# Twenty-six steps of an eight-core two-layer transformer kernel given to another engine, with all instruction orders rewritten

**Trace summary.** How to read it: one execution, slowest core, us unless ns; L and a number is a source line. 1 busy time by engine, 2 the same in 40 slices (tenths; PEclk the granted TensorE clock), 3 DMA queues, 4 the chain that set the end, 5 groups by cost and what they waited for, 6 DMA issues and landing times.

```text
span 308.0 us, 7026 instructions; the slowest of 8 cores (303.0 to 308.0 us)
## 1 busy us (share of the span) xinstructions
PE 239.4 (78%) x2766; PEld 187.9 (61%) x2766; DVE 231.5 (75%) x475; ACT 214.1 (70%) x317; POOL 131.3 (43%) x172
## 2 busy tenths in 40 slices
PE   0042578778869999987699896999983799999985
PEld 0022454645445778765377785787963587889874
DVE  2599997987997578579969874999996935987211
ACT  0239885784324743269688895999998989999901
POOL 2039019549202840447883751864407090325000
PEclk9999975799996999999969997999997879999999
DMA  6999995015610424544100071450000081000000
GB/s 163 310 330 320 243 245 173 2 33 106 157 52 0 101 37 139 138 139 107 36 0 2 2 227 48 141 139 0 2 3 0 7 244 45 2 2 20 2 19 17
DMA packets 33157, 28.91 MB, mean 94 GB/s; under 512 B 1476, under 2 KB 30692, under 8 KB 32484
## 3 DMA queue, kind: packets, MB, share of 16 engines
q1 hardware_dynamic: 33124, 28.46, 33.2%
HBM read 19.48 MB, written 8.91 MB: 92 GB/s over the span
## 4 chain that ended last, share of the span: by engine, by line
PE 48%; DVE 22%; ACT 8%; DMA 8%; issue 6%; POOL 4%; SPq 1%; DVEq 0%; ACTq 0%; POOLq 0%
PE pu L2207 11%; PE pav L2207 7%; DMA k_st<-scr 3%; PE pm L2228 3%; DMA scr<-parts 3%; DVE zmin L685 3%; DMA x<-in_x_own 3%; DVE nmax L705 2%; ACT prob L1548 2%; PE pu L1970 2%; PE pav L2013 2%; PE pu L2013 2%; PE pav L1986 2%; DVE pst L575 2%; DVE zs L908 2%
## 5 line engine op out<-in xcount | busy, mean ns | idle before, releaser
L685 DVE TENSOR_REDUCE zmin<-zc 128x8 f32<-128x1024 f32 (+1 forms) x20 | 23.8, 1212 | 0.3
L1287 POOL TENSOR_TENSOR zs<-zc,zs 128x1024 f32<-128x1024 f32 x7 | 16.6, 2367 | 16.6 <-ACT zc L1607 16.6
L2207 PE MATMUL pu<-hid,h1t 128*128 128x256 f32 x96 | 22.7, 383 | 0.5 <-DVEq L926 0.4
L1606 ACT ACTIVATE zs<-zc 128x1024 f32<-128x1024 f32 x20 | 20.9, 1046 | 0.1
L705 DVE TENSOR_REDUCE nmax<-pu 128x4 f32<-128x768 f32 (+1 forms) x18 | 17.5, 993 | 4.6 <-PE pu L1902 4.6
L1292 POOL TENSOR_TENSOR zs<-zs 128x1024 f32<-128x1024 f32 x7 | 14.2, 2046 | 15.6 <-ACT zs L1649 15.6
L1607 ACT ACTIVATE zc<-zc 128x1024 f32<-128x1024 f32 x20 | 20.8, 1042 | 0.0
L1649 ACT ACTIVATE zs<-zs 128x1024 f32<-128x1024 f32 x20 | 20.5, 1045 | 0.0
L1548 ACT ACTIVATE prob<-pu 128x1024 f32<-128x1024 f32 x17 | 16.9, 1026 | 4.5 <-PE pu L1970 4.5
L2207 PEld LDWEIGHTS pu<-hid,h1t 128*128 128x128 f32 x96 | 17.5, 190 | 3.5 <-DVEq L926 0.7
L2054 PE MATMUL pm<-pack_early,xn 128*128 128x128 f32 x16 | 3.8, 325 | 18.8 <-POOL xf L1226 16.7
(11 more groups left out here) (313 smaller groups left out, 762.7 us busy)
## 6 DMA issues: line engine op xcount, KB each, us to landing
scr<-parts SPq DMA_DIRECT2D x16, 192.0 KB, 2.6
scr<-parts SPq DMA_DIRECT2D x8, 384.0 KB, 3.3
zc<-in_x_all SPq DMA_DIRECT2D x2, 1024.0 KB, 13.2
zs<-in_x_all SPq DMA_DIRECT2D x2, 1024.0 KB, 16.2
scr<-parts SPq DMA_DIRECT2D x16, 128.0 KB, 3.1
q_st<-scr SPq DMA_DIRECT2D x8, 256.0 KB, 5.0
k_st<-scr SPq DMA_DIRECT2D x8, 256.0 KB, 5.7
q_st<-scr SPq DMA_DIRECT2D x4, 512.0 KB, 4.9
```

The source lines that it names most:

```text
L685: V.tensor_reduce(out=dst, in_=src, axis=AX_X, op=ALU.min).then_inc(min_taken.sem, 1)
L1287: G.tensor_tensor(zs[:, c], zc[:, c], zs[:, c], ALU.add).then_inc(sum_done[n], 1)
L1606: S.activation(low, z, ACT.Sqrt, bias=(MIN_COSH - 1.0) / 2, scale=0.5)
L2207: last = PE.matmul(u.ap[:, c * T:(c + 1) * T], w[:, k, c * P:(c + 1) * P], src[:, k, :], start=(k == 0), stop=(k == HC - 1))
```

**Old kernel.**

| what | value |
|---|---|
| time, median of 3 (range) | 308.1 us (308.04 to 308.94) |
| span of the profiled execution, slowest core | 308.0 us |
| spans of the 8 cores | 303.0 to 308.0 us |
| TensorE busy | 239.4 us (78%) |
| VectorE busy | 231.5 us (75%) |
| ScalarE busy | 214.1 us (70%) |
| GpSimd busy | 131.3 us (43%) |
| 20 to 40 us: TensorE, VectorE, ScalarE, GpSimd busy | 7.71, 19.68, 17.92, 8.46 us |
| 200 to 220 us: the same | 19.95, 19.18, 19.48, 11.75 us |
| 280 to 308 us: the same | 23.04, 7.44, 14.11, 1.82 us |

**Reference program.**

```python
xn = layernorm(x)
q, k, v = split(xn @ qkv_w + qkv_b)                      # 16 heads of 8
local = softmax(where(0 < q_pos - k_pos <= 128, q @ k.T / sqrt(8), NEG)) @ v
rq, (rk, rv) = xn @ rq_w + rq_b, split(mean4(xn) @ rkv_w + rkv_b)   # 64 latents, 4 heads
remote = (softmax(where(latent < chunk, rq @ rk.T / sqrt(8), NEG)) @ rv) @ rout_w + rout_b
gate = sigmoid(local @ gl_w + remote @ gr_w)
attn0 = (gate * local + (1 - gate) * remote) @ out_w + out_b
x2 = layernorm(xn, eps=1e-3) * ln_gamma + ln_beta
gamma, beta = max(abs(x2)), mean(abs(weight))            # gamma over all 32 sequences
w_q = clip(round(weight / (beta + 1e-5)), -1, 1)
ffn0 = clip(x2 * 128 / gamma, -128 + 1e-5, 128 - 1e-5) @ w_q * (gamma * beta / 128)
x = x + attn0 + ffn0

xn = layernorm(x)
spike = sigmoid(xn @ w_sur + b_sur) > threshold
q, k, v = split(xn @ W_qkv + b_qkv)
tq, sq = expmap0(q); tk, sk = expmap0(k)                 # cosh and sinh of the Minkowski norm
dist = arccosh(max(tq @ tk.T - sq @ sk.T, 1 + 1e-7))
attn1 = (softmax(where(causal, -dist ** 2 / sqrt(8), -inf)) * spike @ v) @ W_out + b_out
h = silu(xn @ w1.T * s1) * (xn @ w2.T * s2)
h = gelu(gelu(h @ h1.T * sh1) @ h2.T * sh2)
out = x + attn1 + h @ w3.T * s3
```

**Modification.** No arithmetic is new except where the engines' versions of a step differ in their instructions. As many as 26 steps go to another engine that already has the function, the calls of every engine and the DMA queue stand in another order, and the uses of the five PSUM buffers are dealt out anew. Counted over the lists: VectorE gives up 3 of 13 sum_cosh, 2 of 10 square_log, 2 of 3 half_normed and its one deep_weights, and gets one normed and 2 sinh_series; GpSimd has 3 sum_cosh and one deep_weights more, and one normed and 2 sinh_series fewer; ScalarE has 2 half_normed and 2 square_log more, and 23 in place of 24 table loads. Steps such as split and clamp_cosh also change places between engines. The wait for the constants moves into clear_queries, and maxima_t waits for the window maxima that now come last. The new BANK_USES and the middle of the longer lists are left out below.

```diff
@@ -58,41 +58,43 @@
 
 EXP_ORDER = (5, 1, 0, 2, 4, 3)
 
+LAST_MAXIMA = (3, 4, 2, 2)
+
 WEIGHT_HOLDERS = [(0, 0), (0, 1), (0, 2), (1, 0), (0, 3), (1, 1), (1, 2), (1, 3)]
 
...
@@ -456,47 +458,47 @@
                 use("yffn", s).wait_drained(sp)
                 sp.dma_start(out_seq[s], x[:, s]).then_inc(out_done.sem, 16)
 
+            load_chunk(0)
+            load_x()
             load("early")
             load("first")
-            load_x()
-            load_chunk(0)
             load_chunk(1)
             load_chunk(2)
+            load_ternary()
+            load("rest")
+            load_scales()
             load_chunk(3)
-            load("rest")
-            load("near")
-            load_scales()
+            write_parts(0, 0)
             load("first_bf")
-            load_ternary()
-            write_parts(0, 0)
-            load_deep(1)
             unstack(0, 0)
             shift_ones()
+            load_deep(1)
             load_deep(0)
-            write_parts(0, 1)
+            load("near")
             stack_maxima(0, 0)
             stack_maxima(0, 1)
+            write_parts(0, 1)
             unstack(0, 1)
             write_parts(0, 2)
...
@@ -950,233 +952,228 @@
                 u.wait_full(dve)
                 V.tensor_tensor(x[:, s], u.ap[:, 0:T].rearrange("p (k d) -> p k d", k=BLK), x[:, s], ALU.add).then_inc(u.free, 1)
 
+            chunk_moments(0)
+            chunk_scales(0)
             value_weights()
             latent_gates()
             moments0()
+            scales()
             constants()
-            scales()
             scales_again()
-            normed(0)
-            chunk_moments(0)
             chunk_moments(1)
-            chunk_scales(0)
+            normed(1)
             chunk_scales(1)
             normed(2)
             chunk_moments(2)
+            split(0, 0)
+            ternary_magnitudes()
+            chunk_scales(2)
+            half_most(0)
+            pool_tokens(0)
             chunk_moments(3)
-            chunk_scales(2)
+            values0(0)
             half_normed(3)
-            half_normed(5)
-            ternary_magnitudes()
-            pool_tokens(0)
-            half_most(0)
-            layer1_weights()
-            last_weights()
+            latent_projections(0)
+            normed(3)
             chunk_scales(3)
-            half_normed(4)
-            latent_projections(0)
             half_most(1)
-            deep_weights(1)
             half_most(2)
             half_most(3)
             window_maxima(0, 0)
             window_maxima(0, 5)
+            half_most(4)
+            window_maxima(0, 4)
+            window_maxima(0, 1)
             window_maxima(0, 2)
-            window_maxima(0, 4)
             window_maxima(0, 3)
-            window_maxima(0, 1)
-            values0(0)
             latent_maxima(0)
...
-            square_log(0, 4)
-            values0(3)
             projected1(2, 1)
             projected1(2, 0)
             minkowski(2)
             spikes(2)
+            sinh_series(2)
+            embedding(2)
+            values0(3)
             gate_values(2, "f1_0")
...
@@ -1324,32 +1321,31 @@
                 G.tensor_tensor(zsr[:], zsq[:], zsr[:], ALU.add).then_inc(zsum_ready.sem, 1)
 
             clear_keys()
+            clear_values()
             variance_again()
+            normed(0)
             normed_again(0)
             residual0(0)
             normed_again(2)
-            split(0, 0)
-            clear_values()
-            normed(1)
             normed_again(1)
+            normed_again(3)
             split(0, 1)
-            clear_values1()
-            residual0(1)
-            normed(3)
+            deep_weights(1)
             deep_weights(0)
-            residual0(2)
+            window(0, 5)
             latent_scaled(0)
-            window(0, 5)
             window(0, 1)
             window(0, 0)
             clip_input(0)
             window(0, 2)
             window(0, 4)
             window(0, 3)
-            normed_again(3)
             split(0, 2)
             latent_scaled(1)
+            residual0(1)
             power1(0)
+            residual1(0)
+            clip_input(1)
             window(1, 5)
             window(1, 1)
             window(1, 0)
@@ -1357,31 +1353,32 @@
             window(1, 4)
             window(1, 3)
             sinh_series(0)
-            clip_input(1)
+            split(1, 0)
             power1(1)
+            residual1(1)
+            residual0(2)
+            clear_values1()
             latent_scaled(3)
-            residual1(0)
-            residual0(3)
-            values1(0)
             split(0, 3)
             window(2, 5)
             window(2, 1)
+            residual0(3)
+            values1(0)
             window(2, 0)
             window(2, 2)
             window(2, 4)
+            clip_input(2)
             window(2, 3)
             sum_cosh(0, 0)
-            clip_input(2)
+            sum_cosh(0, 1)
+            sum_cosh(0, 3)
+            sum_minima(0)
+            sinh_series(1)
+            square_log(0, 3)
+            power1(2)
+            values1(1)
             clip_input(3)
-            sum_cosh(0, 1)
-            sum_minima(0)
-            sum_cosh(0, 3)
-            sinh_series(1)
-            square_log(0, 2)
-            power1(2)
-            split(1, 1)
-            residual1(1)
-            sinh_series(2)
+            split(1, 2)
             window(3, 5)
             window(3, 1)
             window(3, 0)
@@ -1390,23 +1387,24 @@
             window(3, 3)
             sum_cosh(1, 0)
             sum_cosh(1, 1)
-            values1(1)
-            sum_cosh(1, 4)
             sum_minima(1)
-            square_log(1, 0)
+            square_log(1, 3)
             square_log(1, 1)
             power1(3)
-            sinh_series(3)
+            values1(2)
+            sum_cosh(2, 0)
+            sum_cosh(2, 2)
             sum_minima(2)
+            sum_cosh(2, 3)
             square_log(2, 3)
-            square_log(2, 2)
-            square_log(2, 1)
-            values1(2)
+            sum_cosh(3, 0)
+            sum_cosh(3, 4)
+            sum_minima(3)
+            values1(3)
+            square_log(3, 2)
             residual1(2)
-            sum_cosh(3, 0)
-            sum_minima(3)
             square_log(3, 1)
-            values1(3)
+            square_log(3, 4)
             residual1(3)
 
         @block.scalar
@@ -1436,6 +1434,7 @@
                 S.activation(rs2[:], ve2[:], ACT.Sqrt).then_inc(root0b, 1)
 
             def clear_queries():
+                act.wait_ge(consts_set, 1)
                 flat = q_st[0][:].rearrange("p h e t -> p (h e t)").bitcast(F32)
                 S.activation(flat, bc(zero[:], list(flat.shape)), ACT.Copy).then_inc(q_cleared, 1)
 
...
@@ -1663,49 +1662,50 @@
                     u.wait_drained(act)
                     act.sem_inc(exp1_done.sem, 1)
 
-            act.wait_ge(consts_set, 1)
             S.preload_act_table_set(SQRT)
+            chunk_roots(0)
+            half_normed(1)
+            half_normed(0)
             deviation()
             deviation_again()
-            chunk_roots(0)
+            clear_queries()
+            chunk_roots(1)
             transposes0(0)
-            chunk_roots(1)
+            half_scaled(0)
             operands0(0)
-            half_normed(1)
+            half_normed(2)
             chunk_roots(2)
-            half_normed(0)
+            half_normed(5)
+            half_scaled(2)
+            half_scaled(1)
+            transposes0(1)
             chunk_roots(3)
-            half_normed(2)
-            half_scaled(0)
-            clear_queries()
-            half_scaled(2)
-            transposes0(1)
-            half_scaled(1)
+            half_normed(4)
+            operands0(1)
+            half_scaled(3)
+            half_scaled(4)
             half_normed(6)
-            half_scaled(3)
-            operands0(1)
-            half_scaled(4)
             half_normed(7)
+            shift_part("mT", 0, 0)
             half_scaled(5)
-            shift_part("mT", 0, 0)
             S.preload_act_table_set(EXP_TANH)
             latent_weights(0)
-            transposes0(2)
             half_scaled(6)
...
             root(3, 3)
             root(3, 4)
+            attended1(2)
             minima_root(3)
             S.preload_act_table_set(LOG_EXP)
             log(3, 0)
+            log(3, 1)
             minima_log(3)
-            log(3, 1)
             log(3, 2)
+            log(3, 3)
             shift_part("mT1", 1, 3)
-            attended1(2)
             S.preload_act_table_set(GELU)
+            gelu2(3)
+            values_shifted(3)
             gelu3(2)
             S.preload_act_table_set(LOG_EXP)
-            log(3, 3)
+            log(3, 4)
             weights1(3, 0)
+            weights1(3, 3)
+            weights1(3, 1)
+            y1_copied(2)
             weights1(3, 2)
-            log(3, 4)
```

(204 more changed lines are left out.)

406 lines of the change are left out of this document (161 added, 245 removed), and 37 rows, old and new, of the table BANK_USES.

**Predicted.** The prediction took no single engine as the bound, but a chain of waits with TensorE 48% and VectorE 22%, ScalarE nearly always busy from 200 us; 308.1 - 2 - 1 - 2 = 303.1 us, predicted 303.2 us, range 298 to 309.5.

**After the run.** The edit saved 1.6% of the run time.

The changed kernel took 306.4 us (median of 4 runs, 303.52 to 308.86) against 308.5 us (308.04 to 309.14) for the kernel before. In some executions the cores get a lower granted clock and the time is some per cent longer, so every ratio in this document compares executions without this, for the changed kernel here those of 303.5 and 304.1 us. That ratio is 0.9843 with an interval of 0.9804 to 0.9881. Run again on another chip it took 306.9 against 309.4 us, ratio 0.9931 (0.9894 to 0.9968). So it is faster, by 0.7 to 1.6%, and the exact size depends on the chip.

The account below looks back on a forecast made before the run.

Parts of the forecast that it names:

- the start: Chain through x, its transposes, split, scratch write and read back into k_st: new queue order and engine placement give about 2 us.
- the middle: Keeping GpSimd off VectorE's SBUF steps, plus five passes leaving VectorE against two series taken over: 1 us together.
- the end: End of the kernel: one table load goes and last gelu2 work comes before the last attention, about 2 us.
- 3 us each from the write and the read of the scratch round trip: At the start, about 1.9 MB of loads queued behind the round trip: 3 us from the write, 3 us from the read.
- 3 us as the price of the later x: At the start, x's deviation waits behind two ScalarE halves, first normalisation on slower GpSimd; with split on VectorE, costs 3 us net.
- The stretching: In the middle, VectorE's sums and squares lengthened beside GpSimd, means against medians: 1.1 us in all, part on the path.
- The relief of VectorE: In the middle, five passes leaving VectorE take 6 us from it; two series it takes over give some back.
- a table load of 1.28 us that goes: At the end of the kernel, one table load of 1.28 us disappears, part of about 2 us.
- the last gelu2 and a quarter of its matmuls moved ahead of the last attention: At the end, this work comes before the last attention in place of after it, part of about 2 us.
- The other side: Late x not bought back by the emptier queue, new orders open TensorE waits in the middle: about 311 us; slower 0.23.

**Why the prediction came out near the time, and for partly wrong reasons.**

The forecast was 303.2 us with a range of 298 to 309.5 us; 306.4 us was measured, and 308.5 times the ratio 0.984 is 303.7 us. Direction and size were right on the first chip; on the second the gain was half of the forecast (2.4 us of 309.35). The sum had three terms: 2 us from the start, 1 us from the middle, 2 us from the end. The start gave nothing that lasted, the middle about 4 us, the end 1.5 us. That the total still came out near 303 us is luck: the first two errors cancel.

**Main cause.** The gain is made after the first 50 us, where the new placement and the new order together take VectorE out of the chain of waits, which is the work that ended last, followed back step by step to what released it. From layer 0 of the second sequence to the end the median core takes 180.4 us changed and 185.9 us before; with everything after the first 50 us changed and the start left old the kernel ran at ratio 0.9934, and with only the start changed at 1.0073. From 118 us to the end VectorE has 39.4 us of the chain before and 7.4 us after, and 6.8 us with the start left old (medians of the 8 cores); GpSimd has 7.4 us before and none after. What is left is TensorE (111 and 120 us, at a lower granted clock after) and ScalarE (15.7 and 40.5 us). ScalarE, full from 200 to 280 us in both kernels at 38 of each 40 us, has less idle time ahead of that: 38.6 us of work between 118 and 165 us in place of 32.3 on core 6, as the exponentials of the second sequence's norm start at 135 in place of 161 us and its first gelu at 151 in place of 174. The early work alone is not enough. With the new order only up to 165 us ScalarE did 39.1 us there, then 24.1 us from 165 to 200 us in place of 29.4, VectorE still had 24.9 us of the chain, and the gain was gone.

**Placement and order work only together.** With the 8 sums and squares that GpSimd had got put back on VectorE, the changed kernel took 316.7 us on a chip where the kernel before took 313.5, and VectorE had 48.7 us of the chain after 118 us. It then had 26 such passes, against 18 changed and 23 before, so this prices more than the change moved. The same 8 passes given to GpSimd in the old order made the kernel before slower by 1.7%; GpSimd then had 22 such passes, against 17 in the changed kernel. With the new order only up to 165 us and the old one behind it the kernel took 315.1 against 313.5 us. How the gain divides between the new PSUM uses, TensorE's order and the engine lists is open.

**"The start gives about 2 us": wrong.** The prediction took 3 us each from the write and the read of the scratch round trip, as 1.9 MB of loads go behind it, and 3 us as the price of the later x. The mechanism is there: on core 0 the write landed in 3.2 in place of 7.8 us and the k_st read in 6.4 in place of 7.7 us, 5.9 us together, though far more of it on the write, and x was no hindrance, since the split ended at 27 us in both kernels, so that the 3 us price was wrong as well. The first window maximum came 3.7 us earlier. But the step that carried this to the end failed: the lead of 3.7 us was spent before 118 us, and layer 0 of the second sequence was then 2.4 us later than before (119.7 against 117.3 us). Part of it had been borrowed. The kernel before scales the layer-1 weights ahead of the first maximum (five steps and the hidden matrix, 35 to 45 us), the changed one behind it, from 53 us on, and the matrix on GpSimd. With the old first part under the new rest the median core ended at 299.3 us, against 299.6 us with the new one. A lead there bought nothing in this kernel, while a delay cost in full: with the 1.9 MB queued first again the first maximum came 5.9 us later and the end 6.3 us later.

**"Less stretching of VectorE's passes and fewer of them, 1 us together": mis-sized, and the wrong quantity read.** The stretching, priced from the means of 1244 and 1297 ns at 1.1 us at most, was to go away. On seven of eight cores it did for the sums (means of 1217 to 1219 ns), but it grew for the squares: on core 0 VectorE's average 1444 ns after, 1297 before, and GpSimd's own 2123 ns after, 2046 before. The relief of VectorE was put at well under 1 us, since the 6 us of five passes were set against the two series it takes over. But with 8 passes of 1.22 us put back, 9.8 us of work, the stretch to the end was 7.5 us longer (187.9 against 180.4), and the chain held 8.6 us of VectorE's sums between 200 and 280 us. Of the 5.5 us gained from the second sequence's layer 0 to the end, some 4 us are left for the middle when the end's 1.5 us are taken off. The prediction added up what VectorE would save in work, and not which passes TensorE and ScalarE wait for.

**"The end gives 2 us": right in the order, wrong in the table load.** The term rested on a table load of 1.28 us that goes and on the last gelu2 and a quarter of its matmuls moved ahead of the last attention. The move is there. The load is not: the whole kernel has 23 in place of 24, but behind 264 us core 6 has four in both, and the last one now stands between the last attention and the last gelu:

```profile
293.39 1.28 ACT L1888 ACT_TABLE_LOAD   x1
```

On one core the time from the start of the last attention's matmuls to the end of TensorE's work is 13.3 us (284.60 to 297.85) in place of 14.8 us (286.94 to 301.74): 1.5 us, and so from the order alone. TensorE's last stretches before, with idle time and what ended it in brackets:

```profile
286.94 2.86 PE L2013 MATMUL pav<-prob,v_st 128*32 128x128 f32 x158 [0.66 <-ACTq L1664]
...
299.69 2.05 PE L2228 MATMUL pm<-pack_rest,hid 128*128 128x128 f32 x16 [0.73 <-ACT hid L1602]
```

and after:

```profile
284.60 2.75 PE L2014 MATMUL pu<-prob,v_st 128*32 128x128 f32 x150
...
295.80 2.05 PE L2229 MATMUL pm<-pack_rest,hid 128*128 128x128 f32 x16 [0.73 <-ACT hid L1601]
```

**The other side.** The prediction gave 311 us for the case that the start is not bought back and the new orders open waits in the middle. The start indeed brought nothing, and the middle closed waits instead.

**What to carry to other kernels.**

Ask of a moved step whether the chain of waits runs through it, and not how much work its engine saves: here VectorE's 39.4 us of the chain fell to 7.4 while its busy time on core 6 fell by 7 us. Where a later stretch has an engine that is full, here ScalarE from 200 us, work brought forward helped only where the order kept that engine fed up to there; a lead won elsewhere, here 4 us at the first window maximum, may be worth nothing at the end. A step moved to another engine pays only with an order that leaves the slower engine its time: the same 8 passes on GpSimd were worth 7.5 us in one order and cost 6.2 us in the other (192.1 against 185.9 us to the end). Test such a change by cutting it in time and swapping the halves, and compare intervals within each core, as the slowest core's time alone moved by several microseconds from chip to chip (308.5, 309.3 and 313.5 us for the same kernel).

**What the runs showed of the hardware.**

Where VectorE and GpSimd each ran a pass with two inputs from SBUF at the same time, the one that began later waited for the other. Both engines on core 6 of the changed kernel (start us, us, instruction):

```profile
206.93 4.73 POOL L1289 TENSOR_TENSOR zs<-zs 128x1024 f32<-128x1024 f32 x2 [5.45 <-ACT zs L1648]
...
207.95 1.96 DVE L910 TENSOR_TENSOR zs<-zs 128x1024 f32<-128x1024 f32 x1
...
272.87 1.89 POOL L1289 TENSOR_TENSOR zs<-zs 128x1024 f32<-128x1024 f32 x1
...
273.80 2.05 DVE L910 TENSOR_TENSOR zs<-zs 128x1024 f32<-128x1024 f32 x1
```

An undisturbed square takes 1.89 us on GpSimd and 1.22 us on VectorE. GpSimd's second square would end at 272.87 + 1.89 = 274.76 us; VectorE's, begun at 273.80, ends at 275.85, which is 1.09 us behind that, nearly its own length. In the first case VectorE's ends at 209.91, 1.09 us behind GpSimd's first (206.93 + 1.89 = 208.82), and GpSimd's pair is lengthened by 0.95 us (4.73 - 2 x 1.89). The Trainium skill's page "SBUF — State Buffer" says under "Who interferes with whom" that a VectorE instruction with two SBUF inputs contends with a GpSimd instruction that reads SBUF, and under "Terms" that the shared port pair is held for the full instruction; by that rule the trace agrees, with 1.09 us from the end of GpSimd's pass to the end of VectorE's both times.

A longer wait fell on the layer-1 weights. On core 6 of the changed kernel, GpSimd and VectorE:

```profile
50.94 4.54 POOL L1312 TENSOR_TENSOR h1t<-h1t,zc 128x2048 f32<-128x2048 f32 x1
```

```profile
52.26 1.22 DVE L607 TENSOR_REDUCE zs<-hid 128x1 f32<-128x1024 f32 x1 [0.26 <-ACT hid L1449]
53.40 2.63 DVE L629 SCALAR_TENSOR_TENSOR pack_near<-pack_near,zc 128x512 f32<-128x512 f32 x1
```

The weight step (L629) took 0.68 us in the kernel before. It began inside GpSimd's 4.54 us and ended at 56.03 us, 0.55 us after it, so a step of 0.68 us lost nearly 2 us. The reduction ahead of it (L607), with one input, ran inside the same GpSimd pass and took its usual 1.2 us.
